# A capacity search in two interleaved halves, with the gathers' places changed, in a graph layer with a mixture of experts

### What does this kernel compute?

```python
x = x + gnn(layernorm(x)) + linear_attention(layernorm(x))     # x: 1250 x 512
xf = layernorm(x)
...
cap = int(CF * T / NE)                       # CF 1.2, T 1250, NE 8: 187 slots per expert
probs = softmax(xf @ gate_w.T + gate_b)
topw, topi = top_k(probs, 2)
wm = where(routed, w_te, -1.0)               # weight of token t for expert e
sel_w, sel_idx = top_k(wm.T, cap)            # each expert takes its cap heaviest tokens
xg = xf[sel_idx]
h = gelu(einsum('ecd,edh->ech', xg, w1) + b1)            # 512 -> 2048
out = einsum('ech,ehd->ecd', h, w2) + b2                 # 2048 -> 512
x = x + zeros.at[sel_idx].add(out * sel_w)
```

### What does the change do?

The search runs as two halves of four experts, each with its own semaphores and PSUM bank, their steps interleaved on VectorE; the loop of 3 times 5 rounds is unrolled. The bits of every round come from a table that GpSimd fills early, in 45 small memsets, in place of two shifts in each round. VectorE waits, after `tokens(0)`, until both gathers of the first expert are issued. The gather for the next expert stands one piece sooner in GpSimd's program.

```diff
+        unit = keep("unit", [TP, ROUNDS, 3], I32)
...
                             pattern=[[0, 1]], channel_multiplier=1).then_inc(join_made, 1)
             pool.wait_ge(edge_step, EDGE_STEPS)
             g.memset(A[:], 0.0).then_inc(A_step, 1)
+            for r in range(ROUNDS):
+                for j in range(3):
+                    last = g.memset(unit[:, r, j:j + 1], (j + 1) << (2 * (ROUNDS - 1 - r)))
+            last.then_inc(unit_made, 1)
 
 
             pool.wait_ge(x2_ready, T)
...
 
             pool.wait_ge(xn2_stored, 16 * T)
             gather(0)
+            pool.sem_inc(first_gathered, 1)
             pool.wait_ge(x2_stored, 16 * T)
             for e in range(NE):
                 for c in range(NP):
                     if e * NP + c + LEAD < NE * NP:
                         split_end(e * NP + c + LEAD)
-                    if c == NCH and e < NE - 1:
+                    if c == NCH - 1 and e < NE - 1:
                         pool.wait_ge(xgT_out, e * 2 + 2)
                         gather(e + 1)
                     if c == NCH + 1 and e > 0:
...
             pe.wait_ge(consts_made, 4)
             with pe.Fori(0, ROUNDS) as n:
                 pe.wait_ge(over_ready, n + 1)
-                mm(bank[0][0:TP, 0:3 * T * NE], ones_b[:], over[:, :, :].rearrange("p j f -> p (j f)"),
+                mm(bank[0][0:TP, 0:3 * T * EH], ones_b[:], over[:, 0].rearrange("p j f -> p (j f)"),
                    start=True, stop=True).then_inc(over_out, 1)
+                pe.wait_ge(over_ready2, n + 1)
+                mm(bank[4][0:TP, 0:3 * T * EH], ones_b[:], over[:, 1].rearrange("p j f -> p (j f)"),
+                   start=True, stop=True).then_inc(over_out2, 1)
 
             def ranks(ps, mask):
 
...
 
             v.memset(thr[:], 0)
             v.memset(more[:], 0)
-            for j in range(3):
-
-                top = (j + 1) << (2 * ROUNDS)
-                v.memset(bits[:, j, :], top - (1 << 32) if top >= 1 << 31 else top)
-                last = v.memset(cand[:, j, :], (j + 1) << (2 * ROUNDS - 2))
-            st(last)
-            with dve.Fori(0, ROUNDS // ROUNDS_TURN) as n:
-                for r in range(ROUNDS_TURN):
-                    k = [0]
-
-                    def link(ins, wait=True):
-                        k[0] += 1
-                        ins.then_inc(srch_step, 1)
-                        if wait:
-                            dve.wait_ge(srch_step, n * (SRCH * ROUNDS_TURN) + (SRCH * r + k[0]))
-
-                    v.tensor_tensor(over[:, :, :].rearrange("p j (t e) -> p j t e", e=NE), bc(tv(wm[:, :]).unsqueeze(1), [TP, 3, T, NE]),
-                                    bc(cand[:, :, :].bitcast(F32).unsqueeze(2), [TP, 3, T, NE]), ALU.is_ge).then_inc(over_ready, 1)
-
-                    link(v.tensor_tensor(thr[:], thr[:], more[:], ALU.bitwise_or), wait=False)
-                    link(v.tensor_scalar(bits[:], bits[:], 2, None, ALU.logical_shift_right))
-                    link(v.tensor_scalar(next_bits[:], bits[:], 2, None, ALU.logical_shift_right))
-                    link(v.tensor_tensor(next_cand[:], next_bits[:], bc(thr[:, :].unsqueeze(1), [TP, 3, NE]), ALU.bitwise_or), wait=False)
-                    dve.wait_ge(over_out, n * ROUNDS_TURN + (r + 1))
-                    link(v.tensor_reduce(n_over[:], bank[0][0:TP, 0:3 * T * NE].rearrange("p (j t e) -> p j e t", j=3, t=T), AX_X, ALU.add))
-
-                    link(v.scalar_tensor_tensor(out=grown[:], in0=n_over[:], scalar=CAP - 0.5, in1=bc(bits[:, 0:1, :], [TP, 3, NE]),
-                                                op0=ALU.is_ge, op1=ALU.mult))
+            dve.wait_ge(unit_made, 1)
+            st(v.tensor_copy(cand[:], bc(unit[:, 0, :].unsqueeze(2), [TP, 3, NE])))
+
+            class Half:
+
+
+                def __init__(self, name, own, ready, out, step):
+                    self.e, self.ready, self.out = own, ready, out
+                    self.over, self.counts = over[:, name], bank[4 * name]
+                    self.name, self.step, self.at, self.n = name, step, {}, 0
+
+                def mark(self, ins, what):
+                    self.n += 1
+                    ins.then_inc(self.step, 1)
+                    self.at[what] = self.n
+
+                def after(self, what):
+                    dve.wait_ge(self.step, self.at[what])
+
+                def compare(self, r):
+                    if r > 0:
+                        self.after("cand")
+                    s4 = [TP, 3, T, EH]
+                    v.tensor_tensor(self.over[:, :, :].rearrange("p j (t e) -> p j t e", e=EH), bc(tv(wm[:, :])[:, :, self.e].unsqueeze(1), s4),
+                                    bc(cand[:, :, self.e].bitcast(F32).unsqueeze(2), s4), ALU.is_ge).then_inc(self.ready, 1)
+
+                def keep_bits(self, r):
+                    if r > 0:
+                        self.after("more")
+                    self.mark(v.tensor_tensor(thr[:, self.e], thr[:, self.e], more[:, self.e], ALU.bitwise_or), "thr")
+
+                def next_bits(self, r):
+                    self.after("thr")
+                    self.mark(v.tensor_tensor(next_cand[:, :, self.e], bc(unit[:, r + 1, :].unsqueeze(2), [TP, 3, EH]),
+                                              bc(thr[:, self.e].unsqueeze(1), [TP, 3, EH]), ALU.bitwise_or), "next")
+
+                def count(self, r):
+                    dve.wait_ge(self.out, r + 1)
+                    self.mark(v.tensor_reduce(n_over[:, :, self.e], self.counts[0:TP, 0:3 * T * EH].rearrange("p (j t e) -> p j e t", j=3, t=T),
+                                              AX_X, ALU.add), "count")
+
+                def enough(self, r):
+                    self.after("count")
+                    self.mark(v.scalar_tensor_tensor(out=grown[:, :, self.e], in0=n_over[:, :, self.e], scalar=CAP - 0.5,
+                                                     in1=bc(unit[:, r, 0:1].unsqueeze(2), [TP, 3, EH]), op0=ALU.is_ge, op1=ALU.mult), "grown")
+
+                def gained(self, r):
+                    self.after("grown")
                     with nc.allow_low_precision(reason="up to three times a power of two: exact as an integer"):
-                        link(v.tensor_reduce(more[:], grown[:, :, :].rearrange("p j e -> p e j"), AX_X, ALU.add))
-                    link(v.tensor_tensor(cand[:], next_cand[:], bc(more[:, :].unsqueeze(1), [TP, 3, NE]), ALU.bitwise_or))
+                        self.mark(v.tensor_reduce(more[:, self.e], grown[:, :, self.e].rearrange("p j e -> p e j"), AX_X, ALU.add), "more")
+
+                def advance(self, r):
+                    self.after("more")
+                    self.after("next")
+                    self.mark(v.tensor_tensor(cand[:, :, self.e], next_cand[:, :, self.e], bc(more[:, self.e].unsqueeze(1), [TP, 3, EH]),
+                                              ALU.bitwise_or), "cand")
+
+            lead = Half(0, slice(0, EH), over_ready, over_out, srch_step)
+            trail = Half(1, slice(EH, NE), over_ready2, over_out2, srch_step2)
+            for r in range(ROUNDS + 1):
+                if r < ROUNDS:
+                    lead.compare(r)
+                if r > 0:
+                    trail.count(r - 1)
+                if r < ROUNDS:
+                    lead.keep_bits(r)
+                if r > 0:
+                    trail.enough(r - 1)
+                if r < ROUNDS - 1:
+                    lead.next_bits(r)
+                if r > 0:
+                    trail.gained(r - 1)
+                if r < ROUNDS:
+                    lead.count(r)
+                if 0 < r < ROUNDS:
+                    trail.advance(r - 1)
+                if r < ROUNDS:
+                    lead.enough(r)
+                    trail.compare(r)
+                    lead.gained(r)
+                    trail.keep_bits(r)
+                    if r < ROUNDS - 1:
+                        lead.advance(r)
+                        trail.next_bits(r)
+            lead.after("more")
+            trail.after("more")
             st(v.tensor_tensor(thr[:], thr[:], more[:], ALU.bitwise_or))
 
 
...
             slot_hot(1)
             first_lo(0, range(CH - 1))
             tokens(0, bank[6])
+            dve.wait_ge(first_gathered, 1)
             first_lo(0, (CH - 1,))
             slot_hot(2)
             tokens(1, bank[6])
```

More of the change, by code:

```diff
@@ L87, in gps_layer @@
     VALS = 5
+    ROUNDS, EH = 15, NE // 2
     HT = HID // P
@@ L236, in gps_layer @@
         wm = moe("wm", flat)
-        bits = moe("bits", [TP, 3, NE], I32)
         thr = moe("thr", [TP, NE], I32)
-        next_bits = moe("next_bits", [TP, 3, NE], I32)
         cand = moe("cand", [TP, 3, NE], I32)
         next_cand = moe("next_cand", [TP, 3, NE], I32)
-        over = moe("over", [TP, 3, T * NE], BF16)
+        over = moe("over", [TP, 2, 3, T * EH], BF16)
         n_over = moe("n_over", [TP, 3, NE])
@@ L298, in gps_layer @@
         over_ready = sem("over_ready"); over_out = sem("over_out"); srch_step = sem("srch_step")
```

(4 more changed lines are left out.)

### What does the profiler show before the change?

One profiled execution on the slowest core, in us unless ns is written; L12 is line 12 of the kernel. 1 busy time (PEld: TensorE's weight loads), 2 busy tenths in 40 slices (PEclk: granted clock), 3 DMA queues, 4 the chain that ended last, 5 costly groups with the idle time before them and its releaser, 6 DMA issues.

```text
span 740.7 us, 13930 instructions
## 1 busy us (share of the span) xinstructions
PE 642.3 (87%) x4497; PEld 574.3 (78%) x4497; DVE 573.6 (77%) x1121; ACT 337.7 (46%) x718; POOL 245.2 (33%) x195
## 2 busy tenths in 40 slices
PE   2998999999999999971266899999999999999993
PEld 2977777777877777750045899999999999999993
DVE  3599999999946565548873968979797979889761
ACT  2521111111153433323003758778695858686741
POOL 4400000000000000010031474776758594957661
PEclk9699999999999999985556999999999999999997
DMA  8800000000001110125023564776858676776711
GB/s 239 230 1 1 0 0 0 0 0 0 1 1 34 50 52 31 55 86 197 0 72 119 172 199 164 240 240 191 264 183 269 212 220 222 256 232 217 225 21 22
DMA packets 43933, 87.37 MB, mean 118 GB/s; under 512 B 2509, under 2 KB 2672, under 8 KB 43907
## 3 DMA queue, kind: packets, MB, share of 16 engines
q1 hardware_dynamic: 40367, 80.80, 33.5%
q0 software_dynamic: 3072, 6.13, 3.8%
q10 hardware_dynamic: 468, 0.10, 0.1%
HBM read 78.85 MB, written 8.18 MB: 118 GB/s over the span
## 4 chain that ended last, share of the span: by engine, by line
PE 51%; DVE 20%; issue 11%; DMA 7%; ACT 5%; POOL 4%; DVEq 1%; SPq 0%; ACTq 0%; POOLq 0%
PE bank L777 11%; PE bank L543 8%; PE bank L778 8%; PE bank L571 6%; DMA xg<-xn_rows,token 6%; PE bank L653 5%; DVE pre L1453 3%; PE bank L595 2%; PE bank L586 2%; DVE hid L1428 2%; ACT parts L987 2%; DVE parts L1415 2%; POOL parts L462 1%; POOL xg L448 1%; DMA raw_qk<-in_L_mix_W_qkv_dram 1%
## 5 line engine op out<-in xcount | busy, mean ns | idle before, releaser
L987 ACT ACTIVATE parts<-raw 128x512 fp32r<-128x512 f32 x256 | 142.4, 618 | 33.4 <-PE bank L778 30.7
L777 PE MATMUL bank<-xgT,parts 128*128 128x376 f32 x512 | 151.6, 339 | 3.2 <-DVE pre L1453 1.9
L777 PE MATMUL bank<-hid,parts 128*128 128x376 f32 x512 | 152.1, 338 | 1.3 <-DVE pre L1453 1.3
L778 PE MATMUL bank<-xgT,parts 128*128 128x256 f32 x512 | 144.0, 281 | 0.0
L778 PE MATMUL bank<-hid,parts 128*128 128x256 f32 x512 | 143.9, 281 | 0.0
L1415 DVE TENSOR_TENSOR parts<-raw,parts 128x512 fp32r<-128x512 f32 x122 | 115.2, 967 | 13.8 <-ACT parts L987 13.8
L460 POOL TENSOR_TENSOR parts<-raw,parts 128x512 fp32r<-128x512 f32 x61 | 88.7, 1454 | 109.2 <-ACT parts L987 109.0
L777 PEld LDWEIGHTS bank<-xgT,parts 128*128 128x128 f32 x512 | 97.3, 190 | 4.2 <-DVE pre L1453 2.4
L425 POOL MEMSET lower_e<- 125x64 f32 x1 | 0.2, 156 | 302.1 <-DVE stats L1289 302.1
L777 PEld LDWEIGHTS bank<-hid,parts 128*128 128x128 f32 x512 | 96.2, 188 | 3.7 <-DVE pre L1453 3.1
L462 POOL TENSOR_TENSOR parts<-raw,parts 128x512 fp32r<-128x512 f32 x61 | 98.9, 1621 | 0.0
(11 more groups left out here) (246 smaller groups left out, 922.1 us busy)
## 6 DMA issues: line engine op xcount, KB each, us to landing
raw<-in_L_ffn_w_dram SPq DMA_DIRECT2D x64, 1024.0 KB, 5.2
out_dram<-X SPq DMA_DIRECT2D x10, 250.0 KB
xn_rows<-xn_t SPq DMA_DIRECT2D x10, 250.0 KB
X<-in_x_dram SPq DMA_DIRECT2D x1, 2240.0 KB
raw_qk<-in_L_mix_W_qkv_dram SPq DMA_DIRECT2D x1, 2048.0 KB, 8.8
raw_g<-in_L_gnn_W_dram SPq DMA_DIRECT2D x1, 1024.0 KB, 18.1
Wv<-in_L_mix_W_qkv_dram SPq DMA_DIRECT2D x1, 1024.0 KB, 21.4
Wo<-in_L_mix_W_out_dram SPq DMA_DIRECT2D x1, 1024.0 KB, 21.3
```

What stands on the lines that cost most here:

```text
L777: mm(ps[:, 0:2 * SLOTS], parts[:, slot, 0, row, cols], moving, start=start, stop=False, skip_group_check=True)
L778: return mm(ps[:, 0:WIDE], parts[:, slot, 1, row, cols], moving[:, 0:WIDE], start=False, stop=stop, skip_group_check=True)
L987: av(parts[:, c % WR, 0, j, :], raw[:, c % WR, j, :], ACT.Copy).then_inc(w_hi_ready, 1)
```

### How long did it take before?

| what | value |
|---|---|
| time, median of 3 runs | 743.32 us (742.1 to 743.69) |
| the profiled execution's own time, its span | 742.43 us, 740.7 us |
| busy share of TensorE / VectorE / ScalarE / GpSimd | 87% / 77% / 46% / 33% |
| the search, 339 to 372 us: VectorE busy, granted TensorE clock | 28.65 of 33 us, 0.50 |
| dependent small VectorE operations of a round (24 elements): mean time of one | 0.18 us |
| the compare and the reduction of a round (240 elements): mean time of one | 0.408 us each |
| issue of one gather on GpSimd, 16 of them: least, median, most | 0.961, 1.238, 6.712 us |
| gather to landing, least, median, most | 4.8, 5.8, 11.8 us |
| first product of the first expert starts | 399.19 us |
| TensorE busy, 482 to 522 us (one expert) | 39.18 of 40 us |

### What did the forecast say?

The prediction took the path setting the end as bound by the search, then the first gather, then later gathers holding a nearly full TensorE: 743.3 - 2.7 - 2.5 - 3.3 = 734.8 us, predicted as 735, range 731.5 to 739.5.

### Did it help?

The kernel now needs 2.3% more time.

The changed kernel takes 759.89 us (757.37 to 760.56) against 743.51 us of the kernel before, measured beside it: ratio 1.0228, 95% interval 1.0204 to 1.0251. It is slower by 16.4 us. The profiled execution took 759.29 us, with a span of 757.5 us.

The account below looks back on a forecast made before the run.

Parts of the forecast that it names:

- 2.7 us in the search: Search before the experts: halves and no shifts cut a round to an estimated 1.87 us, 15 x 0.18 = 2.7 us saved.
- 2.5 in the first gather: First expert's gather: with VectorE paused, transposes start near 393.8 instead of 396.32 us, 2.5 us saved.
- 3.3 in the later gathers: Later experts' gathers: a piece is about 4 us sooner, ending most of TensorE's 4.2 us of waits; 3.3 us counted.
- splits behind the gather come some 3 us later, with pieces to spare: GpSimd's program behind a later gather: splits come some 3 us later, with pieces to spare; no loss counted.
- The slower way that I named: Later gathers in a VectorE burst stretch towards 6.7 us, delaying splits and weight loads; seven experts lose 1.5 each: 748 us; slower 0.04.
- the new round: One search round in halves, 14 VectorE operations instead of 9: estimated 1.87 us against 2.05.
- the bound: First expert's start: VectorE resumes 3.9 us later, and its own work, through the join before the transposes, limits the saving to 2.5 us.

### Why was the prediction wrong?

I forecast 735 us and a faster kernel, by three savings: 2.7 us in the search, 2.5 in the first gather, 3.3 in the later gathers. It became 16.4 us slower. The first two held in direction: the search gave 2.4 us of the 2.7 forecast, and the pause of VectorE while GpSimd issues the first gather gave 4.6 instead of 2.5. The third was right about TensorE's wait and failed in what the move does to the work behind it, and that decides the sign.

**The main cause.** The gather for the next expert stands one piece sooner in GpSimd's program, so the scatter (the indirect DMAs that add an expert's rows to the output) and GpSimd's subtractions behind the scatter come about 1.4 us sooner against VectorE: a run of four subtractions begins 0.2 us after VectorE has begun its last low row of the expert, and that row takes 6.28 us instead of 0.68. VectorE then makes the low part of the gathered rows late, and TensorE waits 3.4 us in six experts and loses about another 1.7 us in each at a lower granted clock (0.59 over the 4.2 us behind one of the waits). The numbers that show it: with only that gather moved, the kernel before took 769.25 us against 742.37; with only that gather put back, the changed kernel took 735.39 us instead of 759.89; and with the gather early but GpSimd made to wait until VectorE has finished that row, 728.17 us. The 1.4 us is read from the start of GpSimd's run against that of VectorE's last low row: 525.24 - 523.65 = 1.59 us before, 519.59 - 519.39 = 0.20 after.

**The step that failed** was "splits behind the gather come some 3 us later, with pieces to spare". I counted when TensorE needs the pieces, and there was spare time for that. I did not ask what runs beside them. And the direction held only for the piece just behind the gather, whose splits come 2.6 us later (measured against ScalarE's next rows: 512.91 to 517.73 before, 511.28 to 513.46 after). Those behind the scatter come 1.4 us sooner, since the gather is out of their way. The trace before had the warning: a VectorE subtraction of the same kind took 3.77 us there beside GpSimd's, one piece ahead of the critical one, where TensorE did not wait for it.

**The slower way that I named** was close in place and wrong in its victim. I had the gathers stretch towards 6.7 us each, seven experts lose 1.5 us each, and 748 us in all (the terms add up to 743.3 - 2.7 - 2.5 + 10.5 = 748.6). No gather issue took over 1.69 us; VectorE's subtraction was stretched instead, and each of six experts lost 4.3 us (from one gather to the next expert's, 44.34 us against 40.06). To any slower outcome I had given a chance of 0.04.

**That TensorE no longer waits for the rows** was right: 4.2 us of waiting in six experts before, none after. The kernel with the early gather and GpSimd held back took 728.17 us, the one with the late gather and no hold 735.39: 7.2 us less, more than my 3.3. The two differ in the gather's place and in the hold, and a late gather with the hold was not run, but the profiled executions show where the time went: spans of 734.9 and 727.2 us, 7.7 apart. With the gathers late TensorE waited 6.1 us for the rows in six experts, and behind the longest of these waits (1.9 us, in the first of the six) its granted clock averaged 0.79 over 8 us (472 to 480), which costs about 8 x 0.21 = 1.7 us. In the kernel with the hold TensorE never waited for the rows, and its clock was 1.00 from 440 to 680 us. My term counted the wait of the kernel before (4.2 us) and no clock; with the earlier start of the experts the wait itself had grown.

**The search.** I laid the new round out at 1.87 us, for 2.7 us in all; it took 1.79 (2.05 before), 3.9 us in 15 rounds. The search as a whole went from 32.0 us (340.14 to 372.16) to 27.6 (341.60 to 369.24), and the first product came 4.25 us sooner with the search alone (394.94 us against 399.19, the search starting at 340.18 and 340.14). Of that the kernel kept 2.4 us: 739.97 against 742.37. Part of the rest is seen: TensorE's six waits for gathered rows grew from 4.2 to 5.9 us in that kernel.

**The pause.** I had VectorE stand still for 3.9 us, until both issues had ended in the trace, and so become the bound. It stood for 1.25 us: GpSimd's increment behind the two issues came at 379.68, before the record of the second one begins (380.81). And still the second issue took 1.49 us; with the pause alone taken out it took 6.71 again. So the fourth join came 9.7 us after the first token numbers (378.28 to 388.01), as against 9.55 before (381.31 to 390.86), and the pause was nearly free. That the fourth join would become the bound was right: the transposes follow it at once. The term was mis-sized: 2.5 us forecast, 4.6 us measured (739.97 without the pause, 735.39 with it).

The Trainium skill, SBUF — State Buffer, section "SBUF: two separate sides", says that a VectorE operation with two SBUF inputs and a GpSimd one that reads SBUF exclude each other, and that whichever starts first keeps the port pair for its whole instruction. (Here `raw` and `parts` lie in SBUF; the banks that TensorE writes are PSUM.) The exclusion agrees with the trace: 6.28 us beside GpSimd's subtractions, 0.68 alone, while two operations of VectorE that read PSUM took 1.00 us beside such a run in the kernel with GpSimd held, and 0.99 us without one. The order and the length do not agree. By that rule the row that starts first would have kept the ports, and a loser waits for one instruction, 1.25 us here; the trace has VectorE's row begin 0.2 us ahead and then wait through four. Elsewhere in the kernel before the two engines took turns: two low rows in a row took 1.79 and 1.78 us (from 513.38), each beside one subtraction of GpSimd (512.91, 514.58). What decides between the two patterns no run here shows.

The same section of the Trainium skill says, of DMAs that GpSimd issues, that it is locked out of the port pair and can't write their descriptors while VectorE runs an operation in a 2-port perf mode. The trace agrees in part: without the pause the issue of 6.71 us ended 0.9 us after VectorE's first break had begun (386.67 against 385.81), though what VectorE ran beside it were comparisons and subtractions of two SBUF inputs, another kind than that sentence names. But the issue of 1.49 us (380.81 to 382.30) lies wholly beside the same kind of work, with no break. So that the stop of 1.25 us makes the second issue short is shown by taking it out; how it does so is not shown.

### What carries over to other kernels?

An instruction that moves in one in-order program shifts everything behind it; check which of those then lies beside an operation of VectorE with two SBUF inputs, above all the last one ahead of a critical hand-over, and not only whether their consumers can wait. A stall that the old trace already shows off the critical path (3.77 us for an operation of 0.68) is a warning: here a shift of 1.4 us brought one like it onto the path. Where GpSimd has slack, one semaphore that makes it wait for VectorE's critical row can be worth more than the move itself: here it took the kernel from 759.89 to 728.17 us; and change one part at a time, since two good parts, the search in halves and the pause (742.37 to 735.39 us together), were hidden behind a bad one.

### What did the runs show of the hardware that I had not expected?

- A subtraction on VectorE stayed blocked through four back-to-back subtractions of GpSimd, 6.28 us, though its record begins 0.2 us ahead of the first of them. GpSimd's spans are rough, so who asked first is not settled. In other places the two engines took turns, one subtraction each.
- An increment placed behind two indirect DMAs in GpSimd's program reached VectorE at 379.68 us, 1.1 us before the second DMA's record begins, so the record of an issue did not tell when the increment behind it comes.
- The normalisation of the last tile (125 partitions, 512 wide) on VectorE took 1.43 us in all four kernels that have the table of bits, and 0.55 us in both that don't; GpSimd's clearing of the gather buffer beside it took 0.94 us in the four and 1.22 to 1.23 in the two. Nothing in these lines was changed but addresses. VectorE's ends 0.3 us behind GpSimd's in the four (331.07 against 330.79 us in the changed kernel), and GpSimd's ends 0.9 us behind VectorE's in the two (330.32 against 329.43 in the kernel before), as if one waited for the other and the order had turned. It costs 0.9 us, and its cause was not tried.
